# Fire block on one core: the sum plane's product formed once in every step, a quarter of the statistics on ScalarE, new orders on all queues

## The chip, the cores and the metric

One core of one Trainium2 chip runs the whole kernel. The metric is the device time of one execution in microseconds (us). The kernel before takes 1553.33 us, the median of three runs (1551.79 to 1556.25).

## The reference, cut to what matters

The input x has 32 images of 512 channels of 56 x 56 pixels, in fp32. The output is x plus a fire block of its group norm:

```
g  = group_norm(x)                       # 32 groups of 16 channels, each over 16 x 56 x 56
s  = relu(squeeze_w @ g + squeeze_b)     # 512 -> 64 channels, 1x1
e1 = relu(expand1x1_w @ s + b1)          # 64 -> 256, 1x1
e3 = relu(conv3x3(s, expand3x3_w) + b3)  # 64 -> 256, padding 1
out = x + concat([e1, e3], channel)
```

## The kernel before, in words

**Tiling.** An image is cut into an upper and a lower half of 28 rows; the two halves of the 64 squeezed channels fill the 128 partitions. A half has two bands of 14 rows, g = 0 and 1, and four quarters of 7 rows. The 512 input channels are four chunks of 128. Two image buffers alternate. A block is one chunk of one band (784 KB for both halves); written (g, c) below.

**3x3 convolution.** For each pair of rows it works on four planes: SUM and DIFF of the two rows, UPPER and LOWER (differences with the neighbouring rows). Each plane is split into a rounded part `p_high` and a rest `p_low`, and a product with a plane is nine passes of two matmuls (`plane`, L283 to L297). An image has four steps s, one for each band and each 128 of the 256 output channels. In steps 1 and 2 TensorE forms DIFF in the shared banks, SUM in the odd banks, UPPER in the even banks and LOWER in the odd banks: four products. VectorE's `base` (L705) adds and subtracts DIFF and SUM into the staging tile, and `add_even` and `add_odd` add the other two. In steps 0 and 3 SUM is multiplied twice, once in front of UPPER in the even banks (`upper_rows`, L327) and once in front of LOWER in the odd banks (`lower_rows_sum`, L333): five products, and `add_even` and `add_odd` use DIFF directly with no `base`.

**Other work of one image.** TensorE: eight 1x1 tiles `tile1` (L299), the squeeze product of the next image in four quarters (L256), and three tiny products of the norm: `group_means`, `group_spread`, `bias_shift`. VectorE: statistics of the next two images (`statistics`, L619, four BATCH_NORM_STATS2 for each block), the chain of norm steps, the planes (`combine`, L677) and `p_low` (`low`, L694). ScalarE: unloading the squeeze (`unload_squeeze`), rounding (`round_planes`, `round_rows`), `keep_diff` (DIFF out of the shared banks), the ReLUs `relu1` and `relu3`, and issuing the stores. GpSimd: `s_low` (`s_split_low`), adding x to the 1x1 tiles (`add1`) and to the 3x3 rows (`finish3`). SP issues the loads.

**Order.** Every engine runs its own hand-written list, `period`, once for each image; a loop covers six images. An engine works strictly down its list, and semaphores join the lists. In a period TensorE does steps 0, 1, 2 of image i, then the squeeze of image i+1, then step 3 of image i. VectorE's list runs: after step 2, statistics of four blocks of image i+2 that have just been reloaded, then `combine` and `low` for band 0 of image i+1, then the additions of step 3, then the statistics of block (1, 2). SP reloads a block of image i+2 when the same block of image i has been stored or read: in the order (0,2), (0,0), (0,3), (0,1), (1,2), (1,0), (1,1), (1,3). Block (1,2) waits for GpSimd's last `finish3` of step 2; block (0,3) waits for the store of (0,1).

**Start.** Image 0 is loaded, then the weights, then image 1. GpSimd alone splits and prepares the 3x3 weights (L593 to L612); TensorE waits for `weights_ready` before the first period.

## Time and profile before

| | before |
|---|---|
| median of 3 runs | 1553.33 us |
| the profiled execution: its own time, its span | 1555.28 us, 1553.5 us |
| granted TensorE clock, mean over the span | 0.99 |
| TensorE busy | 1484.7 us, 96% |
| VectorE busy | 1262.9 us, 81% |
| GpSimd busy | 1150.4 us, 74% |
| ScalarE busy | 813.4 us, 52% |
| bytes moved | 415.05 MB, mean 267 GB/s |

A row of the timeline gives start, duration, engine, line, operation, tiles and count; the bracket at its end gives the idle time before and what ended it. Consecutive instructions of an engine overlap a little, so what an instruction costs on its queue is the distance of the starts, which is smaller than the duration. A row of groups gives busy time and mean duration. A row of DMA issues ends with the time from issue to landing.

### The profile page before, as it was taken

The page shows a single profiled execution, that of the slowest core. Times are in us where ns is not written, and L with a number is a line of the kernel's source. Part 1 is how long each engine was busy: PE and PEld are TensorE (multiplying, and loading weights), DVE is VectorE, ACT ScalarE, POOL GpSimd, SP SyncE. Part 2 cuts the span into 40 slices and gives each one's busy share as a digit, 9 for nine tenths or more (in the row PEclk, how much of TensorE's full clock was granted, in tenths as well). Part 3 has the DMA queues.
Part 4 walks back from the last instruction along what each step waited for, and adds up shares of the span by engine and source line. Part 5 has one row for each costly group of instructions (what it writes and reads, how often), then busy time and mean ns, then how long its engine had stood idle before and what let it go on. Part 6 is the DMA issues. An engine that isn't in the chain of part 4 may idle for free.

```text
span 1553.5 us, 37527 instructions
## 1 busy us (share of the span) xinstructions
PE 1484.7 (96%) x14208; PEld 1239.2 (80%) x14208; DVE 1262.9 (81%) x2304; ACT 813.4 (52%) x1057; POOL 1150.4 (74%) x603
## 2 busy tenths in 40 slices
PE   3599999999999999999999999999999999999997
PEld 1588789888889888888877889777788887888886
DVE  5888888888888888887888888888888888878853
ACT  0355555555555555555555555554555554545554
POOL 4777887777787777886677887577877776877777
PEclk9799999999999999999999999999999999999999
DMA  8288877787867788877788877688777788767734
GB/s 308 97 286 303 280 255 276 272 288 292 299 235 278 270 288 294 296 253 264 265 285 301 293 256 277 236 291 311 266 270 275 266 296 292 279 220 268 282 144 179
DMA packets 140613, 415.05 MB, mean 267 GB/s; under 512 B 8592, under 2 KB 8976, under 8 KB 140432
## 3 DMA queue, kind: packets, MB, share of 16 engines
q1 hardware_dynamic: 70800, 207.05, 39.5%
q10 hardware_dynamic: 69632, 205.54, 34.5%
q8 instruction: 120, 1.97, 0.5%
q14 instruction: 61, 0.50, 0.1%
HBM read 207.03 MB, written 205.52 MB: 266 GB/s over the span
## 4 chain that ended last, share of the span: by engine, by line
PE 86%; DVE 6%; POOL 3%; issue 2%; DMA 1%; SPq 1%; ACT 1%; POOLq 0%; DVEq 0%; ACTq 0%
PE odd L295 23%; PE squeeze L263 21%; PE even L295 20%; PE shared L295 13%; PE shared L316 4%; PE even L316 2%; PE odd L316 1%; DVE shift_terms L669 1%; DMA image<-expand_w_dram 1%; POOL stage L557 1%; DVE shift_parts L667 1%; DVE wsq L662 1%; PE squeeze L275 1%; PE squeeze L271 1%; POOL w_low L611 1%
## 5 line engine op out<-in xcount | busy, mean ns | idle before, releaser
L557 POOL TENSOR_TENSOR stage<-stage,image 128x784 f32<-128x784 f32 x256 | 513.0, 2004 | 293.8 <-ACT stage L459 293.8
L625 DVE BATCH_NORM_STATS2 pieces<-image 128x6 f32<-128x392 f32 x1024 | 496.2, 552 | 27.1 <-DMA image<-x_dram 25.6
L549 POOL TENSOR_TENSOR image<-e_kept,image 128x784 f32<-128x784 f32 x256 | 499.3, 1964 | 6.0 <-ACT e_kept L451 5.9
L459 ACT ACTIVATE stage<-stage,e_bias 128x784 f32<-128x784 f32 x256 | 243.1, 950 | 218.1 <-DVE stage L726 141.0
L263 PE MATMUL squeeze<-image,wsq 128*64 128x392 f32 x2048 | 346.2, 496 | 0.0
L263 PEld LDWEIGHTS squeeze<-image,wsq 128*64 128x64 f32 x2048 | 145.8, 138 | 179.5 <-issue 179.5
L295 PE MATMUL odd<-p_high,w_high 64*128 64x398 f32 x1536 | 275.0, 346 | 1.0 <-DVE stage L733 1.0
L295 PE MATMUL odd<-p_low,w_high 64*128 64x398 f32 x1536 | 270.9, 340 | 0.0
L295 PE MATMUL odd<-p_high,w_low 64*128 64x398 f32 x1536 | 270.6, 340 | 0.0
L451 ACT ACTIVATE e_kept<-shared,e_bias 128x784 f32<-128x784 f32 x160 | 146.6, 916 | 191.0 <-PE shared L316 165.8
L696 DVE TENSOR_TENSOR p_low<-planes,p_high 128x784 fp32r<-128x784 f32 x128 | 154.8, 1210 | 67.1 <-ACT p_high L431 65.8
L295 PE MATMUL even<-p_high,w_low 64*128 64x398 f32 x1152 | 206.4, 343 | 0.0
L295 PE MATMUL even<-p_low,w_high 64*128 64x398 f32 x1152 | 205.8, 342 | 0.0
L295 PE MATMUL even<-p_high,w_high 64*128 64x398 f32 x1152 | 205.3, 341 | 0.0
L542 POOL TENSOR_TENSOR s_low<-rows,s_high 128x784 fp32r<-128x784 f32 x64 | 120.5, 1882 | 75.8 <-ACT s_high L439 75.8
L295 PEld LDWEIGHTS odd<-p_high,w_high 64*128 64x128 f32 x1536 | 151.5, 185 | 12.0 <-DVE stage L733 7.1
L295 PE MATMUL shared<-p_high,w_high 64*128 64x398 f32 x768 | 140.4, 353 | 17.2 <-POOL w_low L611 15.2
L295 PEld LDWEIGHTS odd<-p_low,w_high 64*128 64x128 f32 x1536 | 150.7, 184 | 0.0
L295 PEld LDWEIGHTS odd<-p_high,w_low 64*128 64x128 f32 x1536 | 150.6, 184 | 0.0
L419 ACT ACTIVATE rows<-squeeze,sq_bias 128x392 f32<-128x392 f32 x128 | 75.3, 588 | 141.8 <-PE squeeze L263 141.8
L295 PE MATMUL shared<-p_high,w_low 64*128 64x398 f32 x768 | 135.9, 338 | 4.4 <-issue 4.4
L431 ACT ACTIVATE p_high<-planes 128x784 fp32r<-128x784 f32 x128 | 106.1, 856 | 59.0 <-DVE planes L686 55.1
(82 smaller groups left out, 2182.0 us busy)
## 6 DMA issues: line engine op xcount, KB each, us to landing
image<-x_dram SPq DMA_DIRECT2D x256, 784.0 KB, 7.2
out_dram<-image ACTq DMA_DIRECT2D x128, 784.0 KB, 5.7
out_dram<-stage ACTq DMA_DIRECT2D x128, 784.0 KB, 4.8
image<-expand_w_dram SPq DMA_DIRECT2D x2, 576.0 KB, 11.9
wsq_raw<-squeeze_w_dram SPq DMA_DIRECT2D x1, 128.0 KB, 13.1
image<-expand_w_dram SPq DMA_DIRECT2D x2, 64.0 KB, 12.9
averager<-group_mean_dram SPq DMA_DIRECT2D x1, 64.0 KB, 10.2
sq_bias_raw<-squeeze_b_dram SPq DMA_DIRECT2D x2, 0.2 KB, 10.0
```

What stands on the lines that cost most here:

```text
L263: last = pe.matmul(bank[h * S:(h + 1) * S, 0:QC], wsq[:, k, :], images[b][:, k, h, q * QC:(q + 1) * QC], start=k == 0, stop=k == KC - 1)
L295: last = pe.matmul(banks[:, h, 0:RUN], w[half], layout[half, begin:begin + RUN], start=start and step == 0, stop=stop and step == len(todo ...
L316: last = pe.matmul(banks[:, h, 0:QC], w[half], layout[half, begin:begin + QC], start=step == 0, stop=step == len(todo) - 1)
L419: last = act.activation(rows[:, q * QROWS + 1:(q + 1) * QROWS + 1, :], src, ACT.Relu, bias=sq_bias[:, :])
L431: act.activation(plane_rows(p_high[g], group), planes[:, 2 * group:2 * group + 2, :, :].rearrange("p n r c -> p (n r) c"), ACT.Identity).t ...
L451: act.activation(e1_kept[j % 2][:, :, :], e1_banks(j)[:, :, 0:QC], ACT.Relu, bias=e_bias[:, c:c + 1]).then_inc(e1_relu, 1)
L459: act.activation(rows_of, rows_of, ACT.Relu, bias=e_bias[:, chunk:chunk + 1]).then_inc(e3_relu, 1)
L542: pool.tensor_tensor(s_low[g][:, :], band_rows(g), s_high[g][:, :].bitcast(F32), ALU.subtract).then_inc(s_low_done, 1)
L549: pool.tensor_tensor(res, e1_kept[j % 2][:, :, :], res, ALU.add).then_inc(e1_out, 1)
L557: pool.tensor_tensor(rows_of, rows_of, x_rows, ALU.add).then_inc(e3_out, 1)
L625: dve.bn_stats(pieces[:, k, 2 * q + h, :], images[b][:, k, h, q * QC:(q + 1) * QC]).then_inc(pieces_done, 1)
L696: dve.tensor_tensor(plane_rows(p_low[g], group), planes[:, 2 * group:2 * group + 2, :, :].rearrange("p n r c -> p (n r) c"), plane_rows(p_ ...
```

## The change

1. **SUM once.** Steps 0 and 3 take the form of steps 1 and 2: `diff_plane`, `sum_plane`, `upper_plane`, `lower_plane`, and `base` on VectorE. 1x1 tile 0 moves from the odd to the even banks and to the head of the period.
2. **Chunk 0 on ScalarE.** The statistics of chunk 0 become four ACTIVATE instructions with accumulation for each image (sum and sum of squares of x0 - x, for each band), written to `act_sums`; VectorE turns the sums into mean and variance with four small operations. They use `planes` as their scratch output, so `combine` waits for them (`planes_free`).
3. **Shift by TensorE.** Two VectorE operations (L667, L669) go; `bias_shift` multiplies `wsq` with the group means in eight small matmuls instead of two.
4. **Weights.** GpSimd forms the sums, ScalarE the rounded parts, VectorE the rests.
5. **Orders.** All lists of `period` change. The main lines:

```
 PE:   tile1(0) diff(0) sum(0) upper(0) tile1(1) lower(0) tile1(2) ... (as before to the squeeze)
       diff(3) sum(3) upper(3) lower(3)
 DVE (new list)
       add_odd(k-1, 3)
       combine(i, 1, 0); base(0); combine(i, 1, 1); add_even(0); low(i, 1, 0); add_odd(0); low(i, 1, 1)
       base(1); add_even(1); half of statistics(i+1; 1, 1); add_odd(1)
       other half of (1, 1); statistics(i+1; 1, 3); channel_statistics; norm_means
       base(2); norm_variance; norm_weights; add_even(2); norm_bias; add_odd(2)
       statistics(i+2; (0, 2), (0, 3), (0, 1), (1, 2))
       planes_free; combine(i+1, 0, 0); combine(i+1, 0, 1)
       base(3); low(i+1, 0, 0); add_even(3); low(i+1, 0, 1)
 ACT (new list, its first part)
       relu1(0); relu3(k-1, 3, 1); keep_diff(0); round_planes(i, 1, 0); round_planes(i, 1, 1)
       round_rows(i, 1); store3(k-1, 3); relu1(1); relu3(0, 0); relu1(2); relu3(0, 1); keep_diff(1)
       store1(0, 0); statistic(i+1; 1, 0) twice; relu1(3) ... relu1(5); store1(0, 1) ...
 POOL (new list)
       add1(0); finish3(k-1, 3, 1); s_split_low(i, 1); add1(1); finish3(0, 0); finish3(0, 1)
       add1(2); add1(3); finish3(1, 0); add1(4); finish3(1, 1); add1(5); add1(6); add1(7)
       finish3(2, 0); finish3(2, 1); s_split_low(i+1, 0); finish3(3, 0)
 SP:   order of the loads as before
```

The diff, cut to its core:

```diff
-    E1_IN_EVEN, E1_IN_ODD = (2, 4), (0,)
+    E1_IN_EVEN = (0, 2, 4)
...
             def bias_shift(i):
-                pe.wait_ge(norm_step, i * NORM_STEPS + 13)
-                for h in range(HALVES):
-                    last = pe.matmul(shift_ps[h * S:(h + 1) * S], shift_terms[:, :], ones[:, :], start=True, stop=True)
+                pe.wait_ge(norm_step, i * NORM_STEPS + 12)
+                for k in range(KC):
+                    for h in range(HALVES):
+                        last = pe.matmul(shift_ps[h * S:(h + 1) * S], wsq[:, k, :], group_means_sb[:, k:k + 1],
+                                         start=k == 0, stop=k == KC - 1)
...
-                upper_rows(i, 3)
-                lower_rows_sum(i, 3)
-                lower_rows(i, 3)
+                sum_plane(i, 3)
+                upper_plane(i, 3)
+                lower_plane(i, 3)
...
+            def statistic(i, b, g, n):
+                act.wait_ge(landed[b][g][0], (i - b) * 8 + 16)
...
+                act.activation(nowhere, x_block(b, g, 0), (ACT.Identity, ACT.Square)[n], bias=images[b][:, 0, 0, 0:1],
+                               scale=-1.0, accum_out=act_sums[:, g, n:n + 1]).then_inc(act_sums_done, 1)
...
-            def norm_shift(i):
...
+            def planes_free(i, later):
+                dve.wait_ge(act_sums_done, ACT_SUMS * (i + 1) + 2 * later)
...
                 if has_second:
-                    for n, (g, c) in enumerate(((0, 2), (0, 0), (0, 3), (0, 1))):
+                    for n, (g, c) in enumerate(((0, 2), (0, 3), (0, 1), (1, 2))):
                         statistics(i + 2, b, g, c, n == 0)
                 if has_next:
+                    planes_free(i + 1, has_second)
                     combine(i + 1, 0, 0)
                     combine(i + 1, 0, 1)
+                base(m, k, 3)
+                if has_next:
                     low(i + 1, 0, 0)
+                add_even(m, k, 3)
+                if has_next:
                     low(i + 1, 0, 1)
-                add_even(m, k, 3)
-                if has_second:
-                    statistics(i + 2, b, 1, 2)
```

## Rows read from the trace of the kernel before

**Rows 1.** The page: busy time by engine, and the chain that ended last.

```profile
PE 1484.7 (96%) x14208; PEld 1239.2 (80%) x14208; DVE 1262.9 (81%) x2304; ACT 813.4 (52%) x1057; POOL 1150.4 (74%) x603
...
PE 86%; DVE 6%; POOL 3%; issue 2%; DMA 1%; SPq 1%; ACT 1%; POOLq 0%; DVEq 0%; ACTq 0%
```

**Rows 2.** One period, and all: TensorE timeline, and L271, first to last start.

```profile
749.76 0.45 PE L295 MATMUL shared<-p_high,w_high 64*128 64x398 f32 x2
...
795.94 0.45 PE L295 MATMUL shared<-p_high,w_high 64*128 64x398 f32 x2
...
L271 PE MATMUL squeeze<-mean_var,averager x8: 256/266/277, 80.6 to 219.8; 128*128 128x8 f32 x8
...
L271 PE MATMUL squeeze<-mean_var,averager x8: 256/266/277, 1292.8 to 1436.7; 128*128 128x8 f32 x8
```

**Rows 3.** Timeline of TensorE: one SUM product of nine passes, and the shift's wait.

```profile
702.98 0.34 PE L295 MATMUL even<-p_high,w_high 64*128 64x398 f32 x2
...
704.60 0.34 PE L295 MATMUL even<-p_high,w_high 64*128 64x398 f32 x2
...
738.96 0.28 PE L280 MATMUL squeeze<-ones,shift_terms 128*64 128x1 f32 x4 [0.65 <-DVE shift_terms L669]
```

**Rows 4.** Timeline of VectorE: `base`, `add_even`, one block's statistics, `add_odd`, aggregation.

```profile
771.22 0.97 DVE L711 TENSOR_TENSOR stage<-odd,diff 128x784 f32<-128x784 f32 x1 [0.22 <-PE odd L295]
...
772.99 0.97 DVE L726 TENSOR_TENSOR stage<-even,stage 128x784 f32<-128x784 f32 x1
773.87 1.96 DVE L625 BATCH_NORM_STATS2 pieces<-image 128x6 f32<-128x392 f32 x4
776.03 0.98 DVE L733 TENSOR_TENSOR stage<-odd,stage 128x784 f32<-128x784 f32 x1 [0.19 <-DVE pieces L625]
776.92 1.05 DVE L630 BATCH_NORM_AGGREGATE mean_var<-pieces 128x2 f32<-128x48 f32 x4
```

**Rows 5.** Timeline of VectorE and ScalarE: from the last unload to the planes.

```profile
749.88 0.59 ACT L419 ACTIVATE rows<-squeeze,sq_bias 128x392 f32<-128x392 f32 x1 [0.52 <-PE squeeze L263]
...
711.32 0.56 DVE L686 TENSOR_TENSOR planes<-rows 128x392 f32<-128x392 f32 x1
711.80 0.97 DVE L689 TENSOR_TENSOR planes<-rows 128x784 f32<-128x784 f32 x1
715.60 2.03 DVE L696 TENSOR_TENSOR p_low<-planes,p_high 128x784 fp32r<-128x784 f32 x1 [2.83 <-ACT p_high L431]
...
754.60 0.98 DVE L696 TENSOR_TENSOR p_low<-planes,p_high 128x784 fp32r<-128x784 f32 x1 [0.48 <-ACT p_high L431]
```

**Rows 6.** ScalarE: two groups by form (unloads), then timeline of two roundings.

```profile
L419 ACT ACTIVATE rows<-squeeze,sq_bias 128x392 f32<-128x392 f32 x128 | 75.3, 588 | 141.8 <-PE squeeze L263 141.8
L424 ACT ACTIVATE rows<-squeeze,sq_bias 64x56 f32<-64x56 f32 x64 | 19.4, 303 | 0.8
...
761.61 1.60 ACT L431 ACTIVATE p_high<-planes 128x784 fp32r<-128x784 f32 x2
```

**Rows 7.** GpSimd: the group of `finish3` by form, then timeline of three `add1`.

```profile
L557 POOL TENSOR_TENSOR stage<-stage,image 128x784 f32<-128x784 f32 x256 | 513.0, 2004 | 293.8 <-ACT stage L459 293.8
...
781.22 5.51 POOL L549 TENSOR_TENSOR image<-e_kept,image 128x784 f32<-128x784 f32 x3
```

**Rows 8.** DMA: all loads; then issues at 747.15 (block (1,2)) and 740.26 (block (0,1)).

```profile
DMA to landing us min/median/max: 4.8/7.2/18.9
...
image<-x_dram SPq DMA_DIRECT2D x1, 784.0 KB, 9.0
...
image<-x_dram SPq DMA_DIRECT2D x1, 784.0 KB, 7.0
```

**Rows 9.** Timeline of the start: weights landed, last unload, first product of the first period.

```profile
28.57 0.40 POOL L593 CAST w_high<-image 128x256 fp32r<-128x256 f32 x1 [22.10 <-DMA image<-expand_w_dram]
41.15 0.59 ACT L419 ACTIVATE rows<-squeeze,sq_bias 128x392 f32<-128x392 f32 x1 [2.05 <-PE squeeze L263]
56.33 0.70 PE L295 MATMUL shared<-p_high,w_high 64*128 64x398 f32 x2 [15.22 <-POOL w_low L611]
```

More of the change, by code:

```diff
@@ L202, in fire_kernel @@
         both_sum = w_stage[:, 7, BC:BC + KS * E]
+        above, centre, below = (w3_raw[:, dy, :] for dy in range(KS))
+        W3_FROM = [(UPPER, above, 1.0), (LOWER, below, -1.0), (SUM, both_sum, 0.5), (DIFF, outer_sum, 0.5)]
         block = ctx.enter_context(nc.Block())
@@ L474, in period @@
                 i, b = m * PER_LOOP + k, k % 2
+                relu1(i, 0)
                 if k > 0:
```

268 lines of the change are left out of this document (134 added, 134 removed).

## The prediction

> **What bounds the kernel now.** I read the page first: TensorE is busy 96% of the span, and the chain that ended last runs through it for 86% [rows 1]. VectorE (81%) and GpSimd (74%) follow. Then I laid one period out on the timeline: from one step-3 DIFF product to the next are 795.94 - 749.76 = 46.18 us [rows 2], with TensorE fed without a pause but for 0.65 us at the shift [rows 3]. The norm's first product (L271) occurs once in a period; from its second image at 80.6 to 1436.7 lie 29 periods [rows 2], so the mean is 46.76. One more period reaches 1483.5, and 70 us are left to the end. The span is thus 80.6 + 30 x 46.76 + 70 = 1553.4, as the profile has it; the profiled execution took 1555.28 with what lies around the span, 0.1% above the median of 1553.33, so I carry sums on the span over to the median unchanged. A measurement of this kernel tells a difference of about 0.3% (4.7 us) from none.
>
> So TensorE's own work is the time today, and the question is whether that holds when it gets less work and VectorE, ScalarE and GpSimd are tied to it more tightly.
>
> **What the change takes from TensorE.** A product is nine passes: 704.60 - 702.98 = 1.62 us [rows 3]. Two fewer in each period: -3.24. The 0.65 us wait for the shift's operands goes too, since they come earlier. Eight small matmuls in place of two are 16 instructions in place of 4 (0.28 us, 0.07 each [rows 3]): +0.84. Work left: 46.18 - 3.24 - 0.65 + 0.84 = 43.1 us. If TensorE stayed the bound the gain would be some 100 us.
>
> **What it gives VectorE.** Two more `base` calls: two operations in 772.99 - 771.22 = 1.77 us [rows 4], so +3.54. Two blocks less of statistics (1.9 each on the queue [rows 4]): -3.8; one aggregation and the two shift operations go, some seven small ones come. VectorE's total hardly moves. What moves is order, so I walked one period of the new lists by these rows, t = 0 at the step-3 DIFF product.
>
> - *Step 3.* The last unload ends 0.7 after t = 0 [rows 5]; `combine` for the next image can run from 0.8 to 2.65 (two of 0.48, one of 0.9 [rows 5]). `base(3)` needs the SUM product's result, 3.24 + 0.2 = 3.44, and ends at 5.3; LOWER could have gone at 4.86: stall 0.45. `low` and `add_even(3)` (0.89 and 0.97) let `tile1(0)` go at 7.2, not 6.95: 0.25.
> - *Step 0 into 1.* DIFF of step 1 overwrites the banks of tile 1, so it waits for `relu1(1)`, which ScalarE's list now has behind `round_planes(1,1)` and `round_rows(1)`, and that rounding behind `combine(1,1)`, which VectorE's list has behind `base(0)`. From the end of SUM: 0.2 + 1.77 + 0.97 + 0.75 + 0.75 (two roundings, 1.60 overlapped [rows 6]) + 0.92 + 0.1 = 5.46. TensorE has two products and two tiles (a tile is three passes, 0.54) to fill it: 4.32. Stall 1.15.
> - *Step 1 into the norm.* `group_means` stands behind SUM of step 2, and needs on VectorE, from SUM of step 1: 0.2 + `base` 1.77 + add 0.88 + half a block 0.94 + 0.15 + add 0.88 + half a block 0.94 + a block 1.9 + aggregation about 1.3 (1.05 today [rows 4], a quarter less, four small operations more) + 0.1 = 9.06. TensorE has four products and two tiles: 7.56. Stall 1.5.
>
> Loop one then has 43.1 + 0.45 + 0.25 + 1.15 + 1.5 = 46.5 us a period: what the products gave, the stalls take.
>
> **The step I think decides.** The new list of VectorE puts the statistics of four reloaded blocks, (1,2) the last, in front of `combine(i+1,0,0)`; before, (1,2) came after step 3's additions. Block (1,2) is reloaded only when `finish3(2,1)` has read it. GpSimd's new list has 14 operations from `s_split_low(1)` to that one. By the walk, SUM of step 0 ends at 10.98, `base` and `combine(1,1)` at 13.9, the roundings at 15.55, and 14 x 1.84 (three start to end in 5.51 [rows 7]) bring `finish3(2,1)` to 41.4, issue of the load 41.55. With L from issue to landing and 2.0 for its statistics, `combine` starts at 43.55 + L; it is wanted at 46.5 + 0.8 = 47.3. `combine` has 0.78 of slack against `base(3)`, and every us beyond that holds LOWER of step 3, hence all that follows. The period is 41.95 + L where that is above 46.5.
>
> L is not shown for this place. All loads take 4.8 at least and 7.2 in the middle; today's load of (1,2), behind two stores and beside a third, took 9.0; that of (0,1), right behind another load, 7.0 [rows 8]. In the new order (1,2) has two loads and two stores issued in the four or five us ahead of it, and the third store after it. I take 7.0, the row it is nearest to; 4.8 and 9.0 are the ends. That gives 48.95.
>
> The Trainium skill, "DMA: Bandwidth & Descriptors", section "Anatomy of one DMA", has a fit for a transfer, for the GpSimd path: about 2.0 us plus the bytes over 436 GB/s. For 784 KB that is an estimate of 3.84 us, which none of the loads here reaches; with it the load would not be the bound, and that case is the second rival.
>
> Of today's 46.76 - 46.18 = 0.58 us per period that the clean one does not have, I keep half. **Sum for a period: 49.25.**
>
> **Other parts.** ScalarE's four accumulations have 1568 elements; the unloads of 392 and 56 elements, 588 and 303 ns [rows 6], give 0.85 ns an element, so 1.6 us each (nothing in the trace accumulates; a separate read-out could make it 2). Two stand in front of `relu1(3)`. DIFF of step 1 goes at 10.98 + 5.46 = 16.5, `keep_diff(1)` ends at 19.7, the two at 22.9, the ReLU at 23.8; DIFF of step 2 wants it four products and two tiles after 16.5, at 24.06. Cover 0.25; at 2 us each the stall is 0.5, or 16 us over the run. The other two run beside the squeeze, where ScalarE idles between unloads. `store1(0,1)` moves behind `relu1(5)` on the queue (at 31): loads (0,3) and (0,1) follow it by some 6 us, and by the walk (0,1) is there at 45, its statistics done at 47: late by 0.6 at most without (1,2), hidden behind it. VectorE's new wait for ScalarE's sums has the aggregation behind it; the sums are 4 us early. `planes_free` waits for sums done at 44: nothing.
>
> *Start.* The weights land at 28.57 [rows 9], as before. GpSimd's three sums end at 34.1, ScalarE's last rounding at 35.0; behind it on ScalarE stand the four unloads with two accumulations, so the last unload ends at about 42.2 (41.75 today [rows 9]). Rounding, then `s_low` by GpSimd: `tile1(0)` at 45, against 56.33 [rows 9], where GpSimd alone prepared the weights. To the first `group_means` of the loop are 22.4 (24.3 today): 67.5 in place of 80.6, a gain of 13. If the weights' parts are slower than this by 2 us the gain is 11.
>
> **Total:** 67.5 + 30 x 49.25 + 70 = 1615 us, 4.0% slower.
>
> **The rivals.** *(1) The load is in time* and loop one alone holds: 46.5 + 0.3 = 46.8 a period, 67.5 + 1404 + 70 = 1541 us, 0.8% faster by the start alone. For it: loads of 4.8 exist, and the page's 3.84 us would do it; at L = 4.55 the two loops meet. Against: three transfers of 784 KB in the neighbourhood took 7 to 9. By 4.8 it is 1549, no difference. *(2) TensorE stays the bound*: VectorE works ahead and the stalls of loop one do not come: 43.1 + 0.3 a period, 1440 us; with half the stalls, 1490. For it: 96% busy today, and VectorE's total does not rise. Against: each stall follows from a fixed order, and the semaphores leave no way round. *(3) The load is later than 7, or GpSimd slower*: `low` at 715.60 took 2.03 in place of 0.98 beside GpSimd [rows 5], and the mean of a `finish3` is 2.00, not 1.84 [rows 7]; 0.16 on each of 14 is +2.2 a period. L = 9.0 gives 1675, 7.0 with this 1681, both together 1741. *(4) The sums do not unload VectorE*: they do not, `base` takes it back; this is in the walk.
>
> **How the numbers follow.** Forecast (load between 5.1 and 9.0): 0.62. Rival 3 beyond 1675: 0.08. Rival 1: 0.21, of which 0.13 faster and 0.08 within 0.3%. Rival 2 and what lies between: 0.09. Faster 0.22, same 0.08, slower 0.70. The range leaves out rival 2 and the worst of rival 3 and goes from 1535 (loop one with a shorter tail) to 1675 (L = 9.0).
>
> **What would show it.** Right: VectorE's longest wait is statistics on a load, some 3 us in each period in front of `combine`; TensorE's busy share falls below 90%, its idle time in front of LOWER of step 3 (on `base`), of `group_means` and of the DIFF product of step 1; the first period starts near 45. Wrong: the load of (1,2) lands in under 4.6 us, or GpSimd reaches `finish3(2,1)` more than 6 us before the squeeze ends, and statistics wait for no DMA; then the period is 46.5 or less. A period near 43.5 would say that the stalls of loop one were mine alone.

## The result and the profile after

| | before | after |
|---|---|---|
| median of the runs shown together, 4 of each | 1553.08 us (1551.79 to 1556.25) | 1752.6 us (1749.52 to 1759.34) |
| ratio to before, 95% interval | | 1.1287 (1.125 to 1.1324) |
| span of the profiled execution | 1553.5 us | 1750.6 us |
| granted TensorE clock, mean | 0.99 | 0.947 |

The change costs 12.9%. The sign was forecast, the size was not: 1615 was predicted, in a range up to 1675. First the page of the kernel after, busy time and the chain that ended last, which answer to [rows 1]:

```profile
PE 1482.2 (85%) x13440; PEld 1199.8 (69%) x13440; DVE 1240.4 (71%) x2245; ACT 1018.2 (58%) x1319; POOL 1101.5 (63%) x589
...
POOL 42%; issue 40%; PE 7%; DVE 4%; DMA 4%; ACT 1%; SPq 1%; POOLq 1%; ACTq 0%; DVEq 0%
```

TensorE is no longer the chain; GpSimd is. (`issue` is time of the chain for which the profile shows no releaser; its longest piece in the period below, 11.3 us, lies between GpSimd's `s_split_low` and `finish3(3, 0)`, while the load, VectorE and TensorE are at work.) The norm's first product, once in a period, first and last start (it answers to the last of [rows 2]):

```profile
L278 PE MATMUL squeeze<-mean_var,averager x2: 256/266/277, 70.3 to 70.4; 128*128 128x8 f32 x2
...
L278 PE MATMUL squeeze<-mean_var,averager x12: 256/274/382, 1405.3 to 1675.2; 128*128 128x8 f32 x12
```

From 70.3 to 1675.2 lie 30 periods: 53.50 us each, where the same count gives 46.74 before. So the account is: start 10.3 us earlier, 30 x 6.76 = 203 us lost in the periods, 4.7 us lost behind the last one. Everything that has to be explained is inside a period. The longest waits of VectorE and TensorE in the whole run (engine, line, what it waited for; us in all, times, longest):

```profile
DVE pieces L635 <- DMA image<-x_dram: 250.0, 91, 7.9
...
PE odd L304 <- DVE stage L731: 153.3, 35, 6.2
```

Statistics on a load, and TensorE's lower product on `base`. One period on VectorE's timeline (t = 0, TensorE's step-3 DIFF product, is at 832.78), and the same place one period on:

```profile
836.74 1.97 DVE L635 BATCH_NORM_STATS2 pieces<-image 128x6 f32<-128x392 f32 x4 [3.55 <-DMA image<-x_dram]
838.63 0.55 DVE L703 TENSOR_TENSOR planes<-rows 128x392 f32<-128x392 f32 x1
...
840.46 0.97 DVE L729 TENSOR_TENSOR stage<-odd,diff 128x784 f32<-128x784 f32 x1
...
850.88 0.97 DVE L729 TENSOR_TENSOR stage<-odd,diff 128x784 f32<-128x784 f32 x1 [2.98 <-PE odd L304]
...
891.90 1.97 DVE L635 BATCH_NORM_STATS2 pieces<-image 128x6 f32<-128x392 f32 x4 [6.03 <-DMA image<-x_dram]
```

The block with the wait of 3.55 (then 6.03) us is (1,2), fourth of the early list. `combine` (L703) starts 5.85 us after t = 0, where the walk had 0.8 as wanted, and `base(3)` (L729) follows at 840.46. TensorE's timeline, from t = 0, shows what stands behind it:

```profile
832.78 0.45 PE L304 MATMUL shared<-p_high,w_high 64*128 64x398 f32 x2
...
837.40 0.34 PE L304 MATMUL even<-p_low,w_high 64*128 64x398 f32 x2
837.58 0.35 PE L304 MATMUL even<-p_high,w_low 64*128 64x398 f32 x2
842.37 0.70 PE L304 MATMUL odd<-p_high,w_high 64*128 64x398 f32 x2 [4.44 <-DVE stage L731]
842.86 0.54 PE L304 MATMUL odd<-p_low,w_high 64*128 64x398 f32 x2
843.19 0.53 PE L304 MATMUL odd<-p_high,w_low 64*128 64x398 f32 x2
...
848.44 0.34 PE L304 MATMUL shared<-p_high,w_high 64*128 64x398 f32 x2
848.62 0.34 PE L304 MATMUL shared<-p_low,w_high 64*128 64x398 f32 x2
```

It idles 4.44 us in front of LOWER, and then the passes start every 0.33 us instead of every 0.18, for 6.1 us. The windows of the same stretch (us; busy time of PE, PEld, DVE, ACT, POOL; granted clock; busy share of the DMA engines; GB/s):

```profile
830.00:832.00 2.00, 2.00 (x14) 0.86 (x12) 0.78 (x2) 1.70 (x4) 0.10 (x1) 1.00 1.03 414
834.00:836.00 2.00, 2.00 (x26) 2.00 (x24) 0.00 (x0) 0.83 (x1) 0.00 (x0) 1.00 1.02 412
838.00:840.00 2.00, 0.00 (x0) 0.00 (x0) 2.00 (x5) 0.30 (x1) 0.00 (x0) 1.00 1.03 416
...
842.00:844.00 2.00, 1.64 (x10) 1.63 (x12) 2.00 (x4) 0.00 (x0) 0.00 (x0) 0.50 0.04 8
844.00:846.00 2.00, 2.00 (x16) 1.99 (x14) 1.13 (x3) 0.95 (x1) 0.86 (x1) 0.50 0.00 0
```

Two things are to be seen. The granted clock is 0.50 (1.2 GHz) where the passes are slow, right behind the wait, and 1.00 (2.4 GHz) ahead of it. And the DMA engines are full, at 412 to 420 GB/s, from 830 to 840, three microseconds beyond the landing of the late load, and then move next to nothing until 852. The load of (1,2), issued when `finish3(2,1)` ended, in this period and the next (DMA issues; they answer to [rows 8]):

```profile
image<-x_dram SPq DMA_DIRECT2D x1, 784.0 KB, 8.3
...
image<-x_dram SPq DMA_DIRECT2D x1, 784.0 KB, 10.0
```

In the eight of these that were issued between 600 and 1000 us it took 8.1 to 10.0, in the mean 8.8. `finish3(2, 1)`, the second operation of the last row, ends at 881.71 (GpSimd's timeline, first and last of the 14 operations from `s_split_low(1)` on):

```profile
855.34 1.86 POOL L569 TENSOR_TENSOR s_low<-rows,s_high 128x784 fp32r<-128x784 f32 x1 [3.79 <-ACT s_high L433]
...
878.05 3.66 POOL L584 TENSOR_TENSOR stage<-stage,image 128x784 f32<-128x784 f32 x2
```

### The profile page after: what moved, and what is told of

Same layout as the page of the kernel before. It is cut to its first block, busy times and chain, and to the rows that moved or that the text cites. A ratio compares the mean times of both kernels' runs of the same rounds, so it can differ in the third digit from the quotient of the medians.

```text
span 1750.6 us, 36551 instructions
## 1 busy us (share of the span) xinstructions
PE 1482.2 (85%) x13440; PEld 1199.8 (69%) x13440; DVE 1240.4 (71%) x2245; ACT 1018.2 (58%) x1319; POOL 1101.5 (63%) x589
## 4 chain that ended last, share of the span: by engine, by line
POOL 42%; issue 40%; PE 7%; DVE 4%; DMA 4%; ACT 1%; SPq 1%; POOLq 1%; ACTq 0%; DVEq 0%
POOL stage L584 20%; POOL image L576 18%; POOL s_low L569 4%; DMA image<-x_dram 3%; PE odd L304 3%; PE shared L304 1%; PE squeeze L270 1%; DVE pieces L635 1%; PE even L304 1%; DMA image<-expand_w_dram 1%; DVE stage L731 1%; DVE planes L707 1%; PE shared L323 1%; PE even L323 0%; DVE stage L729 0%
## 5 line engine op out<-in xcount | busy, mean ns | idle before, releaser
L584 POOL TENSOR_TENSOR stage<-stage,image 128x784 f32<-128x784 f32 x256 | 478.6, 1880 | 368.8 <-ACT stage L464 368.8
L635 DVE BATCH_NORM_STATS2 pieces<-image 128x6 f32<-128x392 f32 x768 | 377.5, 555 | 250.1 <-DMA image<-x_dram 250.0
L304 PE MATMUL odd<-p_high,w_high 64*128 64x398 f32 x1536 | 294.7, 376 | 153.3 <-DVE stage L731 153.3
L304 PE MATMUL odd<-p_low,w_high 64*128 64x398 f32 x1536 | 283.9, 362 | 0.0
L304 PE MATMUL odd<-p_high,w_low 64*128 64x398 f32 x1536 | 283.3, 361 | 0.0
L449 ACT ACTIVATE planes<-image 128x1568 f32<-128x1568 f32 x128 | 205.6, 1606 | 54.3 <-POOL image L576 42.8
L729 DVE TENSOR_TENSOR stage<-odd,diff 128x784 f32<-128x784 f32 x128 | 124.5, 972 | 129.2 <-PE odd L304 116.3
L744 DVE TENSOR_TENSOR stage<-odd,stage 128x784 f32<-128x784 f32 x128 | 124.5, 973 | 36.4 <-PE odd L304 36.1
L304 PEld LDWEIGHTS shared<-p_high,w_high 64*128 64x128 f32 x768 | 79.7, 199 | 88.7 <-ACT e_kept L456 52.2
L304 PE MATMUL shared<-p_low,w_high 64*128 64x398 f32 x768 | 138.8, 352 | 0.0
```

Of the source, the lines that this page charges most:

```text
L304: last = pe.matmul(banks[:, h, 0:RUN], w[half], layout[half, begin:begin + RUN], start=start and step == 0, stop=stop and step == len(todo ...
L449: act.activation(nowhere, x_block(b, g, 0), (ACT.Identity, ACT.Square)[n], bias=images[b][:, 0, 0, 0:1], scale=-1.0, accum_out=act_sums[:, ...
L584: pool.tensor_tensor(rows_of, rows_of, x_rows, ALU.add).then_inc(e3_out, 1)
L635: dve.bn_stats(pieces[:, k, 2 * q + h, :], images[b][:, k, h, q * QC:(q + 1) * QC]).then_inc(pieces_done, 1)
L729: dve.tensor_tensor(of_parity(block, 0), pixels(odd_banks), diff[:, :, :, :], ALU.add).then_inc(base_done, 1)
L744: dve.tensor_tensor(rows_of, pixels(odd_banks), rows_of, ALU.add).then_inc(odd_added, 1)
```

## The experiments

The edits are to the changed kernel unless another is named. A period is always (last - first start of `group_means` in the loop) / 30. Diffs are cut; `...` marks what is left out.

**1. Is it the place of the (1,2) statistics?** Moved to a later slot, in the next period between `low(1, 1)` and `base(1)`; all else of the change stays. (The texts call this the old slot; in the kernel before, these statistics stood behind step 3's additions.)

```diff
-                if k == 0:
-                    statistics(1, 1, 1, 2)
+                if has_next:
+                    statistics(i + 1, 1 - b, 1, 2)
...
-                    for n, (g, c) in enumerate(((0, 2), (0, 3), (0, 1), (1, 2))):
+                    for n, (g, c) in enumerate(((0, 2), (0, 3), (0, 1))):
```

> The changed kernel with one edit: the statistics of block (1,2) leave the list of four in front of combine and go to the next period, in front of base(1), where VectorE idles. Theory (the load of (1,2) stands between GpSimd's finish3(2,1) and combine, and TensorE's clock falls in the wait): both go, the period falls from 53.5 to 46.5 to 47.2 us, the time to 1551, between 1535 and 1575. Rival (the stalls come from base in all four steps and from the tighter lists, wherever the statistics stand): above 1680.

Measured: 1592.39 us, ratio 1.0251 (1.0231 to 1.027), period 48.14, clock 0.994: the theory, though above its upper end (part 5 asks why). Of the 6.76 us a period 5.36 hang on this one place; the rest of the change still costs 1.40. The converse, the kernel before with (1,2) moved into the early list as a fifth block and nothing else:

```diff
-                    for n, (g, c) in enumerate(((0, 2), (0, 0), (0, 3), (0, 1))):
+                    for n, (g, c) in enumerate(((0, 2), (0, 0), (0, 3), (0, 1), (1, 2))):
...
-                if has_second:
-                    statistics(i + 2, b, 1, 2)
```

> The kernel before with one edit: its statistics of block (1,2) move in front of combine, as the change has them. Theory: the load of (1,2) is issued 2.6 us ahead of the squeeze's end and takes some 9 us, so combine comes 7 us late; step 3 has five products there (8.1 us), some 3 us of slack; the period grows by 4 us, and by 2 more if the clock falls: 1660 to 1750. Rival (the place of these statistics is harmless, it is the other parts of the change that cost): 1545 to 1575.

Measured: 1752.16 us (one run), period 53.31, at the theory's upper end. The order alone, without SUM saved, without sums on ScalarE, reproduces the loss; GpSimd stands in its chain too, with 32%.

**2. Is it the load, or the work at that place?** The four statistics stay there but read block (0,2), which is in; the wait for (1,2) moves behind the other statistics of the image. The statistics of chunk 2's lower band are thus of other data.

```diff
-                         statistics(i + 2, b, g, c, n == 0)
+                         statistics(i + 2, b, g, c, n == 0, read=(0, 2) if g else None)
...
```

> The changed kernel with all its work and order, but the four statistics operations in the place of block (1,2) read block (0,2), which has landed long before; the wait for the load of (1,2) stands at the channel statistics instead, where it has long landed. (The statistics of chunk 2 are thereby of other data.) Theory: VectorE's work is the same and only the wait is gone, so the time falls as in the run with the slot: 1535 to 1580. Rival (VectorE's work in front of combine is too much): within 2% of 1752.

Measured: 1605.53 us (one run), period 48.61, above the theory's upper end and far from the rival. VectorE does the same work at the same place, and 4.9 us a period go: it is the wait for the load.

**3. Why does the load take 8.8 us?** Two stores of 784 KB that ScalarE's queue issued just ahead of the load and with it are issued behind `round_planes(i+1, 0, 1)`, where the DMA engines stood idle.

```diff
-                store1(i, b, 1, 1)
...
-                store3(m, k, 2)
...
                     round_planes(i + 1, 0, 1)
+                store1(i, b, 1, 1)
+                store3(m, k, 2)
```

> The changed kernel with two stores issued later and nothing else: store1(1,1) and store3(k,2), which ScalarE's queue issued 3 us ahead of and together with the load of block (1,2), are issued behind the two roundings of the next image's planes, about 15 us later, where the DMA engines stood idle in the changed kernel. Theory (the load of (1,2) takes 8 to 10 us because the DMA engines are full, 410 to 420 GB/s, with what was queued ahead of it; each store of 784 KB holds them 1.9 us): the load takes 4 to 5.5 us, VectorE's wait for it falls by 3 to 4 us a period, TensorE's clock falls less, and the time is 100 to 170 us below the 1753 of the changed kernel, 1580 to 1650. Rival (the load is late because it is issued late, and takes its 8 us whatever else is under way): 1730 to 1760. Third case (the loads that wait for the moved stores, (1,1) and (1,3), now come too late for the statistics in step 1): a new wait there, 1650 to 1730.

Measured: 1643.31 us, ratio 1.056 (1.052 to 1.0599), period 50.12, clock 0.982: 109 us less than the changed kernel, though no work was taken away. The load of (1,2) in this kernel, two of eight periods in the same stretch of the run:

```profile
image<-x_dram SPq DMA_DIRECT2D x1, 784.0 KB, 5.1
...
image<-x_dram SPq DMA_DIRECT2D x1, 784.0 KB, 7.1
```

The eight give 5.1 to 7.1, mean 6.0: 2.8 us less than 8.8, while the theory had 4 to 5.5. So the load was late because the DMA engines were full with what was queued beside it, not only because it was issued late. It still decides: GpSimd has 44% of the chain that ended last. (The load of (1,1), which waits for one of the two stores, left the full stretch with it.) The Trainium skill, "DMA: Bandwidth & Descriptors", section "Queues, rings and completion order", says that a DMA engine takes turns between the queues it has work for; these runs agree as far as they go: stores of one queue lengthened a load of the other, 6.0 to 8.8 us.

**4. What does the clock cost?** Unused products keep TensorE busy through the wait in front of LOWER (they change no output).

```diff
-                lower_plane(i, 3)
+                lower_plane(i, 3, 24 if has_second else 0)
...
```

> The changed kernel with 24 extra pairs of matmuls (some 4.3 us, into banks that are free then) in front of TensorE's wait for base(3); their results are not used. Theory: the wait stays, but TensorE is not idle in it, so its granted clock stays at 1.0 behind it, and the stretch of some 18 passes at 0.33 in place of 0.18 us, 2.7 us a period, goes: 1752 - 30 x 2.7 = 1671, between 1640 and 1710. Rival (the slow clock lies beside other waits and costs nothing): within 1% of 1752.

Measured: 1729.26 us (one run), period 52.73, clock 0.997: between the ranges of theory and rival, a miss. The clock stays up and `base(3)` to `base(0)` takes 9.1 us instead of 10.4, but `combine(1,0)`, now earlier, runs beside GpSimd at 1.69 and 2.25 us (VectorE's timeline, first rows of both `base`):

```profile
833.13 0.97 DVE L736 TENSOR_TENSOR stage<-odd,diff 128x784 f32<-128x784 f32 x1
...
842.22 0.96 DVE L736 TENSOR_TENSOR stage<-odd,diff 128x784 f32<-128x784 f32 x1
```

So 0.8 us a period, 23 us in all, is what the kernel gains when the clock stays up and the collision takes its place. A wait that holds GpSimd's `finish3(3,0)` until that combine is done was to part the two shares:

```diff
+                    pool.wait_ge(planes_done, (i + 1) * SUBS + 3)
                 finish3(m, k, 3, 0)
```

> The changed kernel with the unused products that keep TensorE busy through the wait of the lower product of step 3 (they change no output), and the same wait on GpSimd: finish3(3,0) starts after combine(1,0). Theory (the unused products removed the clock's share, and a collision of that combine with GpSimd ate the rest): the combine takes 0.6 us an operation again and the time is 30 to 70 us below the 1729 of the run with the unused products alone, 1660 to 1700; that is 50 to 90 us below the changed kernel, the clock's share. Rival (the late load alone decides, and the clock cost nothing): 1720 to 1755.

Measured: 1773.97 us (one run), a miss: slower still. The trace says why. With the clock up and the collision gone `base(3)` to `base(0)` takes 7.9 us, but GpSimd, held back, now runs beside `combine(1,1)` and both `low` and waits for ReLUs, and needs 29.1 us where the changed kernel, in the period shown, needed 26.4 for the 14 operations that the load waits for (VectorE's and GpSimd's timelines):

```profile
804.15 0.97 DVE L737 TENSOR_TENSOR stage<-odd,diff 128x784 f32<-128x784 f32 x1
...
812.04 0.97 DVE L737 TENSOR_TENSOR stage<-odd,diff 128x784 f32<-128x784 f32 x1 [1.55 <-PE odd L304]
```

```profile
816.95 2.57 POOL L576 TENSOR_TENSOR s_low<-rows,s_high 128x784 fp32r<-128x784 f32 x1
...
842.37 3.66 POOL L591 TENSOR_TENSOR stage<-stage,image 128x784 f32<-128x784 f32 x2
```

No run shows the clock's share of the time with everything else left as it was.

**5. What holds the version with the old slot at 48.1?** Not the ring of the changed kernel (late load, `base(3)`, `base(0)`, GpSimd's 14 operations, next load): GpSimd had 42% of the chain that ended last there and has 2% here.

```profile
PE 60%; DVE 22%; issue 10%; POOL 2%; ACT 2%; DMA 2%; ACTq 1%; SPq 1%; DVEq 1%; POOLq 0%
```

What stands out is VectorE's `combine(1,0)`, and GpSimd beside it (timelines of VectorE and of GpSimd, old slot alone):

```profile
819.59 1.70 DVE L703 TENSOR_TENSOR planes<-rows 128x392 f32<-128x392 f32 x1
821.21 2.26 DVE L704 TENSOR_TENSOR planes<-rows 128x392 f32<-128x392 f32 x1
823.39 0.96 DVE L729 TENSOR_TENSOR stage<-odd,diff 128x784 f32<-128x784 f32 x1
```

```profile
818.98 1.89 POOL L584 TENSOR_TENSOR stage<-stage,image 128x784 f32<-128x784 f32 x1 [7.32 <-ACT stage L464]
820.82 2.23 POOL L576 TENSOR_TENSOR image<-e_kept,image 128x784 f32<-128x784 f32 x1
```

Its two operations, an addition and a subtraction, each end 0.42 us after the GpSimd operation beside it (820.87 and 821.29, 823.05 and 823.47), and they take 1.70 and 2.26 us where 0.55 is usual. Seven runs followed from here. The first adds the wait on GpSimd, with the second diff of part 4:

> The statistics of block (1,2) in their old slot, and one wait more on GpSimd: finish3(3,0) of an image, the operation that ran beside VectorE's combine(1,0), starts only when that combine is done. Theory (the two subtractions of the combine take 1.70 and 2.26 us instead of 0.55 and 0.56 because GpSimd adds beside them, and this stands on the path to base(0)): the combine goes back to 0.6 us an operation, GpSimd's ring starts no later than it did, and the time falls by 30 to 75 us from the 1592 of the run with the old slot alone, to 1520 to 1560. Rival A (GpSimd's ring is what decides the period there, and the combine's slowness is covered): no change or a loss, 1590 to 1650, since GpSimd starts later. Rival B (the combine is slow for its own sake, whatever GpSimd does): its operations stay at 1.7 and 2.3 us and the time rises.

Measured: 1635.43 us, ratio 1.0507 (1.0473 to 1.0542), period 49.75: the time that rival A gave, though GpSimd has only 9% of the chain. The combine takes 0.56 twice: the collision is its cause. But GpSimd's string of operations starts later, the collisions move to `combine(1,1)` and both `low` (1.34, 1.76, 1.74), and the time rises. Next, the old slot with the two late stores of part 3, and then with `store1(1,0)` moved to the same place:

```diff
-                store1(i, b, 1, 0)
...
                     round_planes(i + 1, 0, 1)
+                store1(i, b, 1, 0)
                 store1(i, b, 1, 1)
```

> The statistics of block (1,2) in their old slot, and the same two stores issued later. In the run with the old slot alone VectorE still waited 2.0 us for each of two loads of the other block in front of combine(0,0), with the DMA engines full. Theory: those two waits lose 1 to 2 us each, the period goes from 48.1 to 45 to 47, and the time to 1490 to 1560 instead of 1592. Rival (the loads (0,2) and (0,3) are late because GpSimd's ring lets them be issued late): no change, 1580 to 1600.

> As the run before, with store1(1,0) moved to the same place too. Theory: 0 to 40 us less than that run, since another 1.9 us of DMA time leaves the full stretch. Rival (load (1,0) waits for that store, and ScalarE's two sums of block (1,0) in step 1 wait for it): 10 to 60 us more than that run.

Measured: 1586.99 (ratio 1.0213, 1.0196 to 1.023) and 1587.4 us (1.0217, 1.02 to 1.0234), periods 48.20 and 48.13. Where the load of (1,2) no longer decides, moving stores gains 5 us, the rival's case in the first, and the third store nothing. The rival of the first had the loads (0,2) and (0,3) late by GpSimd's ring; the second kernel shows that they do not decide either (VectorE's timeline):

```profile
809.24 0.66 DVE L703 TENSOR_TENSOR planes<-rows 128x392 f32<-128x392 f32 x1 [2.00 <-ACT rows L413]
```

Its `combine(0,0)` has all statistics behind it and waits 2.00 us for ScalarE's last unload of the squeeze, and the period is the same. What is left is the loop through TensorE and VectorE: the group's means, the squeeze, step 3, step 0, the channel statistics. On the kernel with two late stores the combine was moved away from GpSimd, without holding GpSimd:

```diff
-                combine(i, 1, 0)
+                if k == 0:
+                    combine(i, 1, 0)
...
                     low(i + 1, 0, 0)
+                    combine(i + 1, 1, 0)
                 add_even(m, k, 3)
```

> The kernel of the old slot with two stores later, and one operation pair moved on VectorE: combine(1,0) of the next image directly behind low(0,0) of step 3, in front of add_even(3), where GpSimd stands idle for 7 us, instead of behind add_odd(3), where GpSimd's finish3(3,0) runs beside it. Theory (VectorE sets the stretch from base(3) to the channel statistics, and the collision costs it 2.9 us there: 3.95 us instead of 1.1): its two operations take 0.6 us each, TensorE's wait of 1.0 us for base(0) goes, the period falls from 48.15 by 1.0 to 2.0 us, and the time to 1520 to 1560. Rival (GpSimd's ring sets that stretch, as in the run with the wait on GpSimd, and gets finish3(3,0) a microsecond later for it): 1585 to 1620. Third case (the collision only moves to the next VectorE operations with two operands in SBUF, the second combine and the two remainders): 1565 to 1585.

Measured: 1601.04 us, ratio 1.0308 (1.029 to 1.0326), period 48.54, a miss. The collision is gone:

```profile
822.50 0.57 DVE L703 TENSOR_TENSOR planes<-rows 128x392 f32<-128x392 f32 x1
822.98 0.56 DVE L704 TENSOR_TENSOR planes<-rows 128x392 f32<-128x392 f32 x1
823.46 0.97 DVE L738 TENSOR_TENSOR stage<-even,stage 128x784 f32<-128x784 f32 x1
```

but `add_even(3)` comes a microsecond later and TensorE waits 1.03 us more for it. One place down, behind `add_even(3)`; and in the second run also `relu1(1)` between the two roundings and `relu1(3)` between the two sums:

```diff
                 add_even(m, k, 3)
+                    combine(i + 1, 1, 0)
...
                 round_planes(i, 1, 0)
+                relu1(i, 1)
                 round_planes(i, 1, 1)
...
-                relu1(i, 1)
...
-                store1(i, b, 0, 0)
...
                     statistic(i + 1, 1 - b, 1, 0)
-                    statistic(i + 1, 1 - b, 1, 1)
                 relu1(i, 3)
+                store1(i, b, 0, 0)
                 relu3(m, k, 1, 0)
+                    statistic(i + 1, 1 - b, 1, 1)
```

> The kernel of the old slot with two stores later; combine(1,0) of the next image stands between add_even(3) and the second low of step 3 on VectorE. In the run with it one place earlier the collision with GpSimd was gone, but TensorE waited 1.03 us more for add_even(3), and the time rose. Theory (what holds these versions is TensorE's own loop: 43.1 us of work and about 5 us of waits, among them 1.2 us in front of LOWER of step 0 that come of the collision): add_even(3) is back in its place, the combine takes 0.6 us an operation for the most part, LOWER of step 0 waits 0 to 0.4, and the time is 1540 to 1570. Rival (VectorE sets the stretch behind base(3), and the second low now collides in the combine's place): 1575 to 1600.

> As the run before, and on ScalarE relu1(1) stands between the two roundings of step 0, and relu1(3) between the two sums of block (1,0), ahead of store1(0,0): in the kernel they start from, DIFF of step 1 waited 0.67 us and DIFF of step 2 0.78 us for them. Theory (the same loop of TensorE): those two waits fall to under 0.3, the group's means take some of it back as VectorE's chain ends no sooner, and the time is 10 to 40 us under that of the run before, 1510 to 1555. Rival (VectorE's chain from base(3) to the channel statistics decides, and TensorE only waits elsewhere): the wait in front of the group's means grows by what the two lose, and the time is within 8 us of the run before.

Measured: 1585.95 (ratio 1.0208, 1.0193 to 1.0223) and 1599.4 us (1.03, 1.0274 to 1.0325), periods 48.10 and 48.33: the rival's case in the first, a miss of both in the second. TensorE's waits in front of the DIFF products of steps 1 and 2, 0.67 and 0.79 in the first, are gone in the second, and come back in front of LOWER of step 1 (0.9) and of the group's means (TensorE's timeline, one row of each kernel):

```profile
842.36 0.38 PE L278 MATMUL squeeze<-mean_var,averager 128*128 128x8 f32 x2 [0.77 <-DVE mean_var L654]
```

```profile
844.23 0.38 PE L278 MATMUL squeeze<-mean_var,averager 128*128 128x8 f32 x2 [1.83 <-DVE mean_var L655]
```

By these waits VectorE's half of the loop, from `base(0)` to the channel statistics, decides there. (The second also has a mean clock of 0.989 where the first has 0.995.) The last run, on the second of these, was to shorten it: the (1,2) statistics fill the 2.1 us in which VectorE waited ahead of `base(0)`, half of (1,1) goes ahead of `base(1)`, and `round_rows(1)` ahead of `relu1(1)`.

```diff
+                if has_next:
+                    statistics(i + 1, 1 - b, 1, 2)
...
                 base(m, k, 0)
...
                 round_planes(i, 1, 0)
+                round_rows(i, 1)
                 relu1(i, 1)
...
```

> The kernel of the run before it (combine(1,0) in the middle, relu1(1) and relu1(3) earlier) with three more moves: the statistics of block (1,2) stand in front of base(0), where VectorE idled 2.1 us; half the statistics of block (1,1) in front of base(1); and ScalarE's round_rows(1) ahead of relu1(1), so that GpSimd's second s_split_low starts 2.5 us earlier. Theory (the period of those versions is a loop through both engines: TensorE from the group's means to SUM of the next step 0, then VectorE without a pause from base(0) to the channel statistics, 18.7 us, with GpSimd's ring 0.5 us behind): the stretch of VectorE is 1.5 to 2 us shorter, TensorE waits less than 0.8 us for the group's means, the period is 46.2 to 46.9 us and the time 1520 to 1555, at or below the kernel before. Rival (GpSimd's ring decides as soon as the other loop is shorter, or the earlier s_split_low slows VectorE's combine(1,1) and low beside it): period 47.3 to 48, time 1570 to 1595.

Measured: 1596.79 us, ratio 1.0274 (1.025 to 1.0299), period 48.42, a miss. GpSimd, now earlier, runs beside more of VectorE's list:

```profile
830.17 1.76 DVE L715 TENSOR_TENSOR p_low<-planes,p_high 128x784 fp32r<-128x784 f32 x1
831.85 0.96 DVE L745 TENSOR_TENSOR stage<-odd,stage 128x784 f32<-128x784 f32 x1
832.73 1.77 DVE L715 TENSOR_TENSOR p_low<-planes,p_high 128x784 fp32r<-128x784 f32 x1
```

Both `low` take 0.8 us longer than alone, and the group's means still wait 1.83. Seven versions lie between 48.1 and 48.6 us a period. In each, what one link of the loop was given came back in another. That the loop through TensorE and VectorE holds them is read from these waits and from the chains; no run made the period shorter, so this is not shown by a change of its own, and whether the change can be ordered to beat the kernel before stays open.

**6. Other orders.** Four runs sought a version that beats both. `relu1(1)`, with what stood ahead of it, in front of both roundings, on the old slot:

```diff
-                round_planes(i, 1, 0)
-                round_planes(i, 1, 1)
                 round_rows(i, 1)
                 if k > 0:
                     store3(m, k - 1, 3)
                 relu1(i, 1)
+                round_planes(i, 1, 0)
+                round_planes(i, 1, 1)
```

> The run with the slot (1592 us, 48.1 us a period) and one more edit: on ScalarE round_rows(1) and relu1(1) move ahead of the two round_planes of band 1, so that relu1(1) no longer stands behind combine(1,1) and base(0). Theory (loop one: DIFF of step 1 waits 1.15 us for relu1(1)): this stall goes, 48.1 - 1.15 = 46.95 a period, 1592 - 35 = 1557, between 1545 and 1572. Rival (what is left in the slot run is not TensorE's wait for relu1(1) but VectorE's combine(1,0) beside GpSimd, 4 us in place of 1): 1585 to 1600, no change.

Measured: 1649.6 us, ratio 1.0624 (1.0583 to 1.0664), a miss. DIFF of step 1 no longer waits, but `store3(k-1, 3)`, in front of `relu1(1)` as before, is now reached earlier and holds ScalarE's whole list until GpSimd has added (waits of ScalarE):

```profile
ACT e_kept L456 <- POOL stage L584: 117.0, 31, 3.9
```

With both combines behind `add_even(0)` and the (1,2) statistics ahead of `base(0)` as well (`relu3(0, 0)` ahead of the roundings, `keep_diff(1)` ahead of `relu3(0, 1)`, `add_odd(0)` ahead of both `low`); then also with `store1(0,1)` ahead of `relu1(5)`; then, without that store's move, with the early list back:

```diff
-                combine(i, 1, 0)
+                    statistics(i + 1, 1 - b, 1, 2)
                 base(m, k, 0)
-                combine(i, 1, 1)
                 add_even(m, k, 0)
+                combine(i, 1, 0)
+                combine(i, 1, 1)
...
+                store1(i, b, 0, 1)
                 relu1(i, 5)
-                store1(i, b, 0, 1)
```

> The slot run with ScalarE and VectorE of step 0 in a new order: VectorE does statistics (1,2), base(0), add_even(0), then both combines of band 1, add_odd(0), low, low; ScalarE does round_rows(1), relu1(1), relu3(0,0), then the two round_planes. Theory: neither relu1(1) nor base(0) stands behind combine any more, so the contended combine(1,0) (4 us) and the wait of DIFF both leave the path: 43.1 + 0.7 + 1.5 = 45.3 a period and 0.3 of the loop's ends, 70.5 + 30 x 45.6 + 74 = 1512, between 1495 and 1535: faster than the kernel before. Rival (SUM once costs VectorE more than it gives TensorE): not under 1550.

> As the run with the new lists, and store1(0,1) in front of relu1(5) on ScalarE as in the kernel before. Theory: the loads (0,3) and (0,1) come some 3 us earlier; in the slot run VectorE's statistics of (0,1) ended 0.2 us ahead of combine, so with the new lists they are just on the edge: 0 to 15 us less than the run with the new lists. Rival (these two loads are what bounds the new lists): 30 us less or more.

> The new lists, but the statistics of block (1,2) in front of combine again, as in the change. Theory of the ring (base(3) to GpSimd's finish3(2,1) to the load to combine): GpSimd's run of 14 operations starts 4.4 us earlier, since round_rows(1) no longer waits for combine, so the ring is 41.95 - 4.4 + L = 46.6 for L = 9, and some 2 us more for the slower clock after the wait: 47 to 49.5 a period, 1555 to 1630. Rival (the place of the statistics costs a fixed 160 us, as between the change and the slot run): 1650 or more.

Measured: 1746.11 (ratio 1.124, 1.1202 to 1.1277), 1747.05 (1.1248, 1.121 to 1.1285) and 1880.44 us (one run). The first is a miss, the moved store of the second makes no difference, and the third is the case of its rival: GpSimd starts its 14 operations 3.3 us earlier after `base(0)`, but needs 34.2 us for them instead of 26.4 (means of images 10 to 25). In the first, both combines run beside GpSimd, at 1.96, 2.25 and 2.61 us in front of `add_odd(0)`, and SUM of step 1 waits 4.16 us for it:

```profile
853.83 0.70 PE L304 MATMUL odd<-p_high,w_high 64*128 64x398 f32 x2 [4.16 <-DVE stage L744]
```

**7. The weights alone**, on three engines, in the kernel before:

```diff
-            pool.tensor_copy(w1_high[:, :], w1_raw)
...
+            act.activation(w1_high[:, :], w1_raw, ACT.Identity).then_inc(weights_high, 1)
...
+            dve.tensor_tensor(w1_low[:, :], w1_raw, w1_high[:, :].bitcast(F32), ALU.subtract).then_inc(weights_ready, 1)
```

> The kernel before with one part of the change alone: the weights are prepared by three engines (sums on GpSimd, roundings on ScalarE, remainders on VectorE), nothing in the images' loop is touched. Theory (in the kernel before the first matmuls wait for GpSimd's chain of weight operations, and nothing behind it fills the gap): 6 to 14 us less, 1539 to 1547, all of it ahead of the second image. Rival (ScalarE's and VectorE's own work of the first image stands on the start's path, so what they take on delays the first planes): 0 to 5 us more or no change, 1552 to 1558.

Measured: 1552.43 us, ratio 0.9999 (0.9986 to 1.0012): no difference, a miss. The first 3x3 product starts at 48.18 (56.33 before, [rows 9]), but the first `group_means` of the loop is at 77.7, only 2.9 us earlier: the first period takes 29.5 us to there instead of 24.3; in it TensorE waits 2.4 us for VectorE's `add_even`, and from 64 to 68 us its granted clock is 0.50. No version beat the kernel before.

## Why the prediction was right and wrong

**Right: what decides.** "The step I think decides" named the place, the block, the load and the chain. From its own clock: `base(0)` was to come at 11.18 after t = 0 and the load to be issued at 41.55. In the period above `base(0)` is 18.10 after t = 0, 6.92 late by the wait and the slow stretch together, and `finish3(2,1)` ends at 881.71, 48.93 after it: 42.0 without the 6.92. The 14 operations of GpSimd were sized well. Parts 1 and 2 show the place, by removing the wait there and by putting it into the kernel before.

The ring of that step (part 5), in means of images 10 to 25 (read from starts and ends on the timelines), beside what the walk had for each link:

| us | walk | changed kernel | clock kept up (part 4) | and GpSimd held | two stores late (part 3) |
|---|---|---|---|---|---|
| `base(3)` to `base(0)` | 7.74 | 9.88 | 9.09 | 7.94 | 9.30 |
| to GpSimd's `s_split_low(1)` | 4.37 | 4.46 | 4.44 | 4.85 | 4.45 |
| to the end of `finish3(2,1)` | 25.85 | 26.38 | 26.38 | 28.73 | 26.38 |
| to the issue of the load | 0.15 | 0.17 | 0.17 | 0.17 | 0.17 |
| L | 7.00 | 8.80 | 8.87 | 8.87 | 6.07 |
| landing to the next `base(3)` | 3.84 | 3.74 | 3.74 | 3.74 | 3.74 |
| sum | 48.95 | 53.43 | 52.69 | 54.30 | 50.11 |

**Wrong, first: L.** The step "I take 7.0, the row it is nearest to" failed: it measured 8.8 (8.1 to 10.0), +1.8 us a period, 54 us in all. The text counted two loads and two stores ahead of the new place and a third store behind; the row nearest to that was the 9.0 of [rows 8], the same block behind two stores and beside a third, not the 7.0. In the kernel before this load took 8.5 in the mean of 29 issues, so its own row was a usual one.

**Wrong, second: a term that was not there.** "The period is 41.95 + L" lets everything behind the late `base(3)` follow at its usual pace. It did not. In the period above `base(3)` to `base(0)` takes 850.88 - 840.46 = 10.42 us, in the mean 9.88, where the walk had 11.18 - 3.44 = 7.74: +2.1 a period, 64 us in all. Two causes overlap there. One is the halved clock behind the wait: 18 passes at 0.33 instead of 0.18 between 842.37 and 848.44. The other is `combine(1, 0)` beside GpSimd, which holds the stretch at 9.09 when the clock stays up; with both gone it is 7.94 (part 4). The walk had neither. With the two terms, and GpSimd's operations 0.6 longer than walked, the sum is 41.95 + 8.8 + 2.1 + 0.6 = 53.45 a period; 53.50 was measured. The upper end of the range took L = 9.0 but not the second term, so it ended at 1675.

**The start** was a hit as a number and not as a reason: 67.5 forecast, 70.3 measured. The first product starts at 46.50 (45 forecast), but part 7 shows that the weights alone bring 2.9 us of the 10.3. Which part brings the others was not tried.

**Loop one** was a miss that the load hid. Rival (1), the load in time, was put at 46.8 a period; with the load out of the way it is 48.1 to 48.6 (parts 1, 2 and 5). Of the four stalls of the walk, with the old slot, LOWER of step 3 measured 0.38 (0.45), the first 1x1 tile none (0.25), DIFF of step 1 0.66 (1.15), the group's means 0.75 (1.5). Two came that the walk had not: 1.01 at LOWER of step 0, from the combine beside GpSimd, and 0.80 at DIFF of step 2, where the walk gave ScalarE's sums 1.6 us and a cover of 0.25 or a stall of 0.5. The accumulating ACTIVATE does take 1606 ns; a separate read-out of 185 ns follows each. These five idle times are 3.6 us; each costs some 0.3 more, as a pass that is followed at once starts the next after 0.18, and the first pass behind a wait after 0.29. So the walk's 43.1 us of work was right (43.1 + 3.6 + 1.4 = 48.1), and its stalls were too few. So rival (1) would not have been faster than before, and most of its 0.13 for faster was misplaced. (The sentence of the prediction that calls the load in time the second rival means this one.)

**Rival (2)** fell: no run had a period below 48.1 with the change's lists. **Rival (3)** holds in its half about the load (9.0 in its price, 8.8 measured), not in the other: `finish3` took 1880 ns in the mean, less than the 2004 of [rows 7], and the 14 operations took 0.5 us longer than walked, where the rival had 2.2. **Rival (4)** was fact: VectorE's busy time went from 1262.9 to 1240.4 us only, as the walk said.

## What to carry to other kernels

When work that waits for a load is moved earlier in a hand-written list, take the load's duration from the bytes that will be in flight at the new place, stores of other queues included, and not from another place's rows. Where the moved wait can stop TensorE for some microseconds, add what it then does at half the clock, and look for what the later work now runs beside. And an operation on the queue of a strict list is worth its cover only while that cover stands: the order in which a store held up a ReLU cost 1.8 us a period more than the old slot alone, the one with both combines beside GpSimd 4.9 (part 6), and a product saved is 1.62.

## What was not expected of the hardware

- After 4.44 us without a product TensorE was granted 0.50 of its clock for some 6 us; dips like this come about once a period, and the mean is 0.947, where the kernel before has 0.99.
- VectorE's addition or subtraction with both inputs in SBUF takes 0.55 us alone and 1.70 to 2.26 beside GpSimd's additions; with GpSimd held back, or the operation moved, it takes 0.56 again. The Trainium skill, "SBUF — State Buffer", section "SBUF: two separate sides", has the port pair that the two share as an exclusive lock held for a whole instruction, for a VectorE operation with two SBUF inputs against GpSimd. The trace agrees: both operations of the combine in part 5 ended 0.42 us after GpSimd's.
- The DMA engines moved 412 to 420 GB/s for some ten microseconds of the period shown and next to nothing in the ten behind them, so a kernel that moves 237 GB/s in the mean was held by its transfers.
